# Node features on chip and one edge column of 25 picked by ScalarE, in a two-layer graph network kernel

**Profile.** The page is one execution under the profiler, slowest core; times in us unless marked ns, Lnnn a source line. Parts: engine busy times, 40 slices in busy tenths (PEclk is TensorE's granted clock), DMA queues, the critical chain, the costliest instruction groups (busy, mean ns, idle before and its releaser), DMA issues.

```text
span 8213.7 us, 57566 instructions
## 1 busy us (share of the span) xinstructions
PE 3532.1 (43%) x12882; PEld 2254.6 (27%) x12882; DVE 2882.1 (35%) x7095; ACT 335.4 (4%) x1142; POOL 6144.3 (75%) x6504
## 2 busy tenths in 40 slices
PE   5444444444444444444633333343433334333333
PEld 4233332333333233333522222222222222222222
DVE  5444444444444444444312222222222222222222
ACT  1000000000000000000000000000000000000000
POOL 6777777777777777777777777777777777777776
PEclk9666666666666666666656666666666666666665
DMA  4333333333333333333433333333333333333334
GB/s 133 91 95 90 94 90 94 94 91 94 90 94 90 94 95 91 94 90 92 112 98 96 90 94 90 94 91 92 96 90 94 90 94 92 92 96 90 94 84 123
DMA packets 339701, 777.03 MB, mean 95 GB/s; under 512 B 151720, under 2 KB 164476, under 8 KB 307676
## 3 DMA queue, kind: packets, MB, share of 16 engines
q0 software_dynamic: 206528, 317.64, 18.5%
q1 hardware_dynamic: 121168, 436.86, 14.4%
q10 hardware_dynamic: 11852, 21.15, 0.8%
HBM read 443.78 MB, written 331.40 MB: 94 GB/s over the span
## 4 chain that ended last, share of the span: by engine, by line
POOL 72%; issue 24%; DMA 2%; PE 1%; DVE 1%; POOLq 0%; ACT 0%; SPq 0%; DVEq 0%; ACTq 0%
POOL rows L385 70%; POOL node_in L417 1%; DMA node_in<-run_rows,end_ids 1%; PE bank L461 0%; DVE run L936 0%; PE bank L544 0%; PE bank L546 0%; DMA msg_table<-msg_out 0%; DVE hot L913 0%; PE spare_bank L512 0%; DVE hot L916 0%; POOLq L77 0%; DMA rows<-in_x 0%; DVE node_in L814 0%; DMA run_rows<-run 0%
## 5 line engine op out<-in xcount | busy, mean ns | idle before, releaser
L385 POOL DMA_INDIRECT rows<-msg_table,ids x6250 | 5917.0, 947 | 1930.5 <-issue 1916.4
L936 DVE SCALAR_TENSOR_TENSOR run<-run,pen,bank 128x96 f32<-128x96 f32 x6250 | 1968.1, 315 | 5055.5 <-PE bank L546 4842.9
L544 PE MATMUL bank<-w_blocks,attr_t 128*128 128x384 f32 (+1 forms) x3500 | 1694.4, 571 | 3618.5 <-DMA rows<-msg_table,ids 3385.5
L544 PEld LDWEIGHTS bank<-w_blocks,attr_t 128*128 128x128 f32 (+1 forms) x3500 | 769.6, 234 | 4264.8 <-issue 3835.5
L546 PE MATMUL bank<-rows,ident 128*128 128x384 f32 (+1 forms) x3500 | 1576.0, 536 | 0.0
L546 PEld LDWEIGHTS bank<-rows,ident 128*128 128x128 f32 x3500 | 771.6, 226 | 581.6 <-issue 288.6
L512 PE MATMUL spare_bank<-hot 128*125 128x100 bf16 x3125 | 361.9, 308 | 866.6 <-DVE hot L916 866.6
L512 PEld LDWEIGHTS spare_bank<-hot 128*125 128x125 bf16 x3125 | 341.7, 227 | 902.5 <-DVE hot L916 902.1
L703 ACT COPY attr_t<-turn_a 128x512 f32<-128x512 f32 x250 | 146.5, 586 | 7476.6 <-PE turn_a L525 7476.6
L913 DVE TENSOR_TENSOR hot<-iota_bank,node_p 128x3125 bf16<-128x3125 f32 x125 | 426.2, 3409 | 5.9 <-issue 3.9
L916 DVE TENSOR_TENSOR hot<-iota_bank,node_j 128x2500 bf16<-128x2500 f32 x125 | 343.9, 2751 | 0.0
(11 more groups left out here) (93 smaller groups left out, 465.2 us busy)
## 6 DMA issues: line engine op xcount, KB each, us to landing
run_rows<-run SPq DMA_DIRECT2D x248, 1200.0 KB, 4.5
attr<-in_edge_attr SPq DMA_DIRECT2D x250, 400.0 KB, 3.3
rows<-msg_table,ids POOLq DMA_INDIRECT x6250, 2.5
msg_table<-msg_out ACTq DMA_DIRECT2D x40, 234.4 KB
root_t<-turned_rows SPq DMA_DIRECT2D x40, 234.4 KB, 3.3
turned_rows<-hot SPq DMA_DIRECT2D x20, 234.4 KB
turned_rows<-hot ACTq DMA_DIRECT2D x20, 234.4 KB
out<-msg_out ACTq DMA_DIRECT2D x20, 234.4 KB
```

The source lines that it names most:

```text
L385: pool.indirect_dma_start(out=rows[:, c, t * D:(t + 1) * D], out_offset=None, in_=table, in_offset=bass.IndirectOffsetOnAxis(ap=ids[:, c, ...
L544: pe.matmul(to, attr_t[0:n * DE, c, g * P:(g + 1) * P], w_blocks[layer][0:n * DE, 0:n * D], start=True, stop=False)
L936: dve.scalar_tensor_tensor(out=run[:, c, t * D:(t + 1) * D], in0=was, scalar=pen[:, c, t:t + 1], in1=bank[BANK_OF[g]][:, s * D:(s + 1) * D ...
```

**Timings so far.**

| what | value |
|---|---|
| time, median of 3 | 8221.04 us (8202.98 to 8221.91) |
| the profiled execution: its own time, not listed apart; the three timed ones | 8202.98, 8221.04, 8221.91 us |
| the profiled execution: its span | 8213.7 us |
| POOL busy | 6144.3 us (75%), 6504 instructions |
| PE busy | 3532.1 us (43%) |
| DVE busy | 2882.1 us (35%) |
| ACT busy | 335.4 us (4%), 1142 instructions |
| chain that ended last | POOL 72%, issue 24%, DMA 2%, PE 1%, DVE 1% |

**Computes.**

```python
def conv(x, src, dst, edge_attr, W_msg, W_edge, W_root, b):
    msg = x[src] @ W_msg + edge_attr @ W_edge
    agg = segment_max(msg, dst, num_segments=N)
    agg = where(isneginf(agg), 0.0, agg)
    return agg + x @ W_root + b

h = maximum(layernorm(x), 0.0)
c1 = leaky_relu(conv(h, src, dst, edge_attr, W1_msg, W1_edge, W1_root, b1))
c2 = leaky_relu(conv(c1, src, dst, edge_attr, W2_msg, W2_edge, W2_root, b2))
out = x + c2
```

**Change tried.** The node features are kept in SBUF, transposed, as `feat_t` (96 partitions and a row of ones, 12500 columns); the stores and loads of `turned_rows` are gone, and PE reads the features of a node group from `feat_t` in steps of 100 columns. In an edge pass POOL gathers 24 of a chunk's 25 columns. For the 25th, SP loads its 128 source numbers into one partition; ScalarE loads them into 32 registers at a time and copies for each the column of `feat_t` that it names to `pick_t`, half of them ahead of its attribute copies and half behind; PE multiplies `pick_t` by `W_msg` into the same PSUM columns. The rings hold 3 chunks (41 rounds of 3 and one of 2) instead of 5, and PE's node passes are unrolled.

```diff
-RING = 5
-STEPS = EPP // (T * RING)
+RING = 3
+CHUNKS = EPP // T
+FULL, LEFT = divmod(CHUNKS, RING)
+LAST = LEFT - 1
+PICKED = 1
+TG = T - PICKED
+BATCH = 32
...
-        turned_rows = [nc.dram_tensor(f"turned_rows{l}", (NG, D, GT * NP), F32).ap() for l in range(2)]
...
+        src_columns = src.rearrange("(p k t) -> k t p", p=P, t=T)
...
-        root_t = sb("root_t", [D + 1, NR, GT * NP])
-
-        node_t = hot[0:D, 0:2 * NR * GT * NP].bitcast(F32).rearrange("p (b n) -> p b n", b=NR)
+
+        feat_t = sb("feat_t", [D + 1, N])
+        feat_by_tile = feat_t[:, :].rearrange("d (p n) -> d n p", n=NODES)
+        picks = sb("picks", [1, RING, PICKED * P], I32)
+        pick_t = sb("pick_t", [D, RING, PICKED * P])
...
             def ids_loads(ph, i, c):
...
+                wait_slot(sp, ph.picked, k - RING + 1)
+                with nc.allow_non_contiguous_dma(reason="one column of src on one partition"):
+                    sp.dma_start(picks[:, c, :].rearrange("o (a p) -> o a p", p=P),
+                                 src_columns[bass.ds(k, 1), TG:T, :]).then_inc(ph.picks_loaded[c], 16)
...
-                        for t in range(T):
+                        for t in range(TG):
                             pool.indirect_dma_start(
...
-                    mm = pe.matmul(bank[b % 2][0:NP, j * D:(j + 1) * D], node_t[:, b, j * NP:(j + 1) * NP],
+                    mm = pe.matmul(bank[b % 2][0:NP, j * D:(j + 1) * D],
+                                   feat_by_tile[0:D, GT * q + j, :],
                                    w_msgs[layer][:, :], start=True, stop=True)
...
-                            mm = pe.matmul(to, ident[:, :], rows[:, c, t * D:(t + n) * D], start=False, stop=True)
+                            if rest:
+                                mm = pe.matmul(to[:, 0:rest * D], ident[:, :], rows[:, c, t * D:(t + rest) * D],
+                                               start=False, stop=True)
+                            for u in range(max(t, TG), t + n):
+                                if u == TG:
+                                    pe.wait_ge(ph.picked, k + 1)
+                                mm = pe.matmul(to[:, (u - t) * D:(u - t + 1) * D],
+                                               pick_t[:, c, (u - TG) * P:(u - TG + 1) * P], w_msgs[layer][:, :],
+                                               start=False, stop=True)
...
-                    act.activation(node_t[:, b, at * NP:(at + tiles) * NP], turn[b % 2][n][0:D, 0:tiles * NP],
+                    act.activation(feat_by_tile[0:D, bass.ds(GT * q + at, tiles), :],
+                                   turn[b % 2][n][0:D, 0:tiles * NP].rearrange("d (s p) -> d s p", p=NP),
                                    ACT.Relu if ph is norm else ACT.Copy).then_inc(ph.copied, 1)
...
+            ids_of = [act.alloc_register(f"pick{n}") for n in range(BATCH)]
+
+            def pick(ph, c, first, last):
+
+                for at in range(first, last, BATCH):
+                    act.load(ids_of, picks[0:1, c, at:at + BATCH])
+                    for n in range(BATCH):
+                        node = act.snap(ids_of[n], min_val=0, max_val=N - 1)
+                        ins = act.copy(pick_t[:, c, at + n:at + n + 1], feat_t[0:D, bass.ds(node, 1)])
+                return ins
+
+            def edge_pass(ph, turned, setup=None):
+                def step(i, slots=RING):
+                    for c in range(slots):
                         k = RING * i + c
+
+                        wait_slot(act, ph.msg_ready, NQ * (k - RING + 1))
+                        act.wait_ge(ph.picks_loaded[c], 16 * (i + 1))
+                        apart(act)
+                        pick(ph, c, 0, PICKED * P // 2)
...
                         act.wait_ge(ph.turned, 2 * k + 1)
                         act.copy(attr_t[:, c, 0:4 * P], turn_a[:, 0:4 * P]).then_inc(ph.copied, 1)
                         act.wait_ge(ph.turned, 2 * k + 2)
                         act.copy(attr_t[:, c, 4 * P:(NQ - 1) * P], turn_b[:, 0:(NQ - 5) * P]).then_inc(ph.copied, 1)
                         act.copy(attr_t[0:DE, c, (NQ - 1) * P:NQ * P], turn_b[0:DE, (NQ - 5) * P:(NQ - 4) * P]
                                  ).then_inc(ph.copied, 1)
-
+                        pick(ph, c, PICKED * P // 2, PICKED * P).then_inc(ph.picked, 1)
```

More of the change, by code:

```diff
@@ L87 @@
 assert NP * NODES == N and NG * GT == NODES and sum(TP_BANKS) == GT and NR % 2 == 0 and NSTEPS * NR == NG
-assert P * EPP == E and STEPS * RING * T == EPP and len(BANK_OF) == NQ and T % 4 == 1
+assert P * EPP == E and CHUNKS * T == EPP and LEFT > 0 and len(BANK_OF) == NQ and T % 4 == 1 and P % BATCH == 0
 def build(nc, x, src, dst, edge_attr, w_msg, w_edge, w_root, bias, out):
@@ L141, in build @@
         pen = sb("pen", [P, RING, T])
-        x_in = rows[0:NP, 0:NR, 0:GT * D]
+        x_in = rows[0:NP, :, :].rearrange("p c n -> p (c n)")[:, 0:NR * GT * D].rearrange("p (b n) -> p b n", b=NR)
         node_in = sb("node_in", [P, NR, GT * D])
         msg_out = sb("msg_out", [NP, NR, GT * D])
-        root_t = sb("root_t", [D + 1, NR, GT * NP])
-        node_t = hot[0:D, 0:2 * NR * GT * NP].bitcast(F32).rearrange("p (b n) -> p b n", b=NR)
+        feat_t = sb("feat_t", [D + 1, N])
+        feat_by_tile = feat_t[:, :].rearrange("d (p n) -> d n p", n=NODES)
+        picks = sb("picks", [1, RING, PICKED * P], I32)
+        pick_t = sb("pick_t", [D, RING, PICKED * P])
         end_ids = sb("end_ids", [P, NR, GT], I32)
@@ L166, in build @@
         seam_max = sb("seam_max", [P, D])
-        dst_i = run[:, 0:2, :].rearrange("p c n -> p (c n)")[:, 0:EPP].bitcast(I32)
-        dst_f = run[:, 2:4, :].rearrange("p c n -> p (c n)")[:, 0:EPP]
-        tmp_f = run[:, 2:5, :].rearrange("p c n -> p (c n)")[:, EPP:2 * EPP]
+        run_flat = run[:, :, :].rearrange("p c n -> p (c n)")
+        dst_i = run_flat[:, 0:EPP].bitcast(I32)
+        dst_f = run_flat[:, 0:EPP]
+        tmp_f = run_flat[:, EPP:2 * EPP]
         bank = [ps(f"bank{i}") for i in range(max(BANK_OF) + 1)]
@@ L197, in __init__ @@
                 if gathers:
-                    s.loaded = sems(name + "_loaded", NR)
                     s.ids_made = sem(name + "_ids_made")
@@ L212, in __init__ @@
                 s.attr_loaded, s.ids_loaded = sems(name + "_attr_loaded", RING), sems(name + "_ids_loaded", RING)
+                s.picks_loaded, s.picked = sems(name + "_picks_loaded", RING), sem(name + "_picked")
                 s.gathered, s.stored = sems(name + "_gathered", RING), sems(name + "_stored", RING)
@@ L231, in gathered_by @@
         def gathered_by(ph, last, c, t):
[L234 to L240, removed]
+            return ph.last_gathered[t // 4] if last and c == LAST else ph.gathered[c]
         def store_msg_rows(engine, ph, layer, it, b):
@@ L264, in load_x, with norm_loads @@
                     sp.dma_start(to[part, :], x_groups[part, NR * it + b, :]).then_inc(x_loaded[b], 16)
-            def norm_loads(it, stores):
+            def norm_loads(it):
                 for b in range(NR):
@@ L272, in norm_loads @@
                     load_x(x_in[:, b, :], it, b)
-                    if stores:
-                        store_turned(sp, norm, 0, it - 1, b)
             def ids_loads(ph, i, c):
-                wait_slot(sp, ph.gathered[c], 16 * T * i)
-                sp.dma_start(ids[:, c, :], src_chunks[:, RING * i + c, :]).then_inc(ph.ids_loaded[c], 16)
+                k = RING * i + c
+                wait_slot(sp, ph.gathered[c], 16 * TG * i)
+                sp.dma_start(ids[:, c, :], src_chunks[:, k, :]).then_inc(ph.ids_loaded[c], 16)
+                wait_slot(sp, ph.picked, k - RING + 1)
+                with nc.allow_non_contiguous_dma(reason="one column of src on one partition"):
+                    sp.dma_start(picks[:, c, :].rearrange("o (a p) -> o a p", p=P),
+                                 src_columns[bass.ds(k, 1), TG:T, :]).then_inc(ph.picks_loaded[c], 16)
             def attr_loads(ph, i, c):
@@ L293, in edge_pass, with step @@
                     attr_loads(ph, 0, c)
-                with sp.Fori(1, STEPS) as i:
-                    for c in range(RING):
+                def step(i, slots):
+                    for c in range(slots):
                         ids_loads(ph, i, c)
@@ L298, in edge_pass, with x_loads @@
                         edge_store(ph, i - 1, c)
[L299 to L305, removed]
+                with sp.Fori(1, FULL) as i:
+                    step(i, RING)
+                step(FULL, LEFT)
+                for c in range(LEFT, RING):
+                    edge_store(ph, FULL - 1, c)
+                for c in range(LAST):
+                    edge_store(ph, FULL, c)
+                edge_store(ph, FULL, LAST, 0, TAIL)
+                edge_store(ph, FULL, LAST, TAIL, T)
+            def x_loads():
                 def loads(it):
                     for b in range(NR):
[L308 to L315, removed]
```

(113 more changed lines are left out.)

**Effect.** Run time went down by 3.8%.

The changed kernel takes 7906.48 us (median of 4 runs, 7905.36 to 7908.76), the kernel before 8221.48 us in the same comparison (8202.98 to 8224.86). The ratio is 0.962, with a 95% interval of 0.9606 to 0.9634: faster by 315 us. The profiled execution took 7905.36 us, its span is 7903.6 us.

A forecast was written before the change was run, and what follows sets the result against it. It took POOL's gathers, 1.25 us each, to bound both edge passes; 8221 - 313 (250 gathers less) - 10 (stores of turned rows) = 7898, rounded to 7900 us, with a range of 7850 to 8700 us.

The forecast's parts named there:

- the stores of turned rows: Norm and middle passes: these stores go; ScalarE waited 9.3 us for them at one line, so 10 us saved.
- The first term: Edge passes: one POOL gather of 25 goes, 250 in all at 1.25 us each, saving 313 us if POOL stays last.
- The rings of 3: Should cost nothing: a slot is free about 11 us after its last gather, with two chunks of some 30 us ahead.
- The work fits into ScalarE's slack: Edge-pass copies and register loads fit POOL's new 30 us period, leaving 2 to 9 us for loads and address arithmetic.
- the bound of 20 to 27 us for the 128 copies: ScalarE's added copies per chunk: between 128 x 0.16 = 20 us and 128 x 0.21 = 27 us.
- The way to slower: ScalarE's chunk doesn't fit: 0.25 us per copy with register work gives 33.2 us, 3.2 over POOL's; 8700 us in all.
- The chance of slower: Whole kernel: probability 0.37 of a slower time, beside 0.60 for faster and 0.03 for within 0.3%.

**Why the prediction was right.**

The forecast was 7900 us, from 250 gathers less at 1.25 us (313 us) and 10 us for the stores of turned rows. Measured: 7906 us, 315 us less. The first term is the gain; the second is not there, and that the sum came within 6 us all the same is partly the spread of the kernel before, whose four runs took 8203 to 8224.9 us. Point by point:

**Main cause: POOL's indirect gathers alone set the length of a chunk, and there are 250 fewer.** With all 25 columns gathered again and nothing picked, the rest of the change kept, the kernel took 8203 us beside 8208 us for the kernel before on the same chip. With 24 gathered and nothing picked it took 7892 us there. The 310.6 us between them are 1.24 us for each of 250 gathers; read off POOL's row of the profile, (busy + issue) / count, it had been 1.25. The two edge passes of the changed kernel gained 153.0 and 153.1 us. The forecast took the distance between two of ScalarE's attribute copies, 30.99 us, for 25 gathers; a chunk of the second edge pass took (3903.5 + 1.25) / 125 = 31.2 us, and the sum did not use the 30.99.

**The stores of turned rows (10 us expected).** This term was mis-sized: by the spans, the stretches outside the edge passes gained 4 us, and the kernel with 25 columns gathered, which keeps all the rest of the change, was 4.7 us faster than the kernel before by the medians, with an interval (ratio 0.9985 to 1.0005) that holds no change. ScalarE's waits of 9.3 us for those stores had not been the last ones. All three of them lie in the middle pass, and there the stretch between the last gather of one edge pass and the first of the next is 156.7 us before and 156.9 us after. The change also has a price in the node passes that the forecast did not name: ScalarE's writes of the turned features last longer into `feat_t` than into the buffer before, 34.0 us in all before and 59.8 us after. Here are the first of these groups before and after; no run isolates what this costs.

```profile
L634 ACT ACTIVATE hot<-spare_bank 96x375 f32<-96x375 f32 x20 | 9.6, 479 | 30.5 <-DMA msg_table<-msg_out 14.6 <-PE spare_bank L447 14.2 <-PE iota_bank L447 1.7
L638 ACT ACTIVATE feat_t<-spare_bank 96x375 f32 (+1 forms) x20 | 16.8, 841 | 16.8 <-PE spare_bank L448 10.3 <-PE iota_bank L448 6.4
```

**The rings of 3 cost nothing.** POOL's idle time between gathers is still issue time, 1842.0 of 1855.4 us, and the other 13.5 us are one wait ahead of an edge pass; it never waits for a slot of the ring.

**The work fits into ScalarE's slack.** That it would fit was right, but by more than was foreseen, since the bound of 20 to 27 us for the 128 copies was too high. It took the duration of a small copy, or the distance behind a copy of 128 columns, as the distance between two copies of one column. They start 0.099 us apart, though each lasts 191 ns, so 128 take 12.7 us. The four register loads, left open in the forecast, take some 1.9 us each, 7.6 us in all. With copies at the upper bound these loads would not have fitted: 27 + 7.6 + 1.2 = 35.8 us against 30.0. They fitted because a copy was cheaper than any row had shown, and in that part the forecast was lucky. ScalarE is taken up for 23.1 us of a 30.0 us chunk and waits for PE for 6.9 us. The Trainium skill, "ScalarE: Activation LUTs", section "What ACT_TABLE_LOAD costs", states that back-to-back ACTIVATEs overlap by about 93 ns; the trace agrees for these copies, 191 - 99 = 92 ns.

**The way to slower was real, but between 32 and 64 picks away.** It was to be 0.25 us for a pick with its register work, and 8700 us. A pick costs 0.161 us from one batch of 32 to the next, and 0.171 us with the turn of the loop. With 160 picks a chunk instead of 128 the kernel took 7895 us, beside 7892 us with none on the same chip and some 7896 us for the change itself, worked out from its ratio of 0.962. With 192 it was 9010 us (one run), since ScalarE's chunk was then 34.5 us and POOL's gathers filled only 30.0. So the slack was worth between 32 and 64 picks with their loads, and a second whole column of 128 picks would be far beyond it. The chance of slower, 0.37, stood for a price that the trace before did not hold.

**What to carry to other kernels.**

Where one engine's instructions set the period, take the price of one from its row as (busy + issue) / count and multiply by the instructions removed; here that gave 313 us where 310.6 were measured, and the traffic and the buffers around them came to 4.7 us by the medians, which is within the noise. Work moved to an idle engine was nearly free up to the wait that its rows showed, here 6.9 us a chunk; past it the excess came back in every chunk (4.5 us, 1115 us in all) and passed through the ring to the engine that had been the bound. A wait for a transfer is worth something only if it ends last: the 9.3 us of them in the middle pass left its length as it was. Price many small instructions by the distance of their starts, not by their duration.

**What the runs showed of the hardware.**

A load of 32 registers from SBUF on ScalarE took 1.96 us, 0.061 us a register. The row has the shortest, median and longest in ns; the gap that it leaves between two batches of copies is 1.90 us.

```profile
L702 ACTq TENSOR_LOAD <-picks x1000: 1938/1961/3443, 93.6 to 7740.6; - x167
```

The Trainium skill, "Runtime: NRT & Kernel Launch", section "Instruction fetch mechanics", states about 200 ns for each register of such a load. The page speaks of loads from HBM; the loads here read SBUF and took less than a third of that.

ScalarE pays once per turn of its long loop, whose body is three chunks. The first batch (a register load and its 32 copies) behind the turn came after a gap of 4.67 us with 128 picks a chunk, 4.74 us with 160 and 7.35 us with 192; elsewhere a chunk's first batch has 2.09 us. Here are the rows behind the turn with 160 and with 192 picks (the first one's gap is that of the turn, though the view puts it down to PE):

```profile
5079.26 2.27 ACT L706 COPY pick_t<-feat_t 96x1 f32 x22 [4.74 <-PE bank L544]
...
5077.54 3.27 ACT L706 COPY pick_t<-feat_t 96x1 f32 x32 [7.35 <-issue]
```

The chain of the run with 192 picks takes that last gap apart (start, duration, what): 2.40 us from the loop's end until the next instruction, and a register load that took 4.64 us instead of 1.96.

```profile
5070.13 2.40 issue
5072.53 0.06 ACTq L735
5072.73 0.06 issue
5072.79 4.64 ACTq L703
```

From the branch of the loop to the next instruction it is 2.4 to 2.5 us (median) with 128, 160 and 192 picks alike, so this part did not grow with the body. The long load, over 3 us, stands behind 79 of the 81 branches with 192 picks, and behind one of 81 with 128 or 160. The instruction queue carried more with each batch (packets, MB, share of 16 engines). With no picks, 128, 160 and 192:

```profile
q14 instruction: 19, 0.16, 0.0%
q14 instruction: 714, 5.85, 0.2%
q14 instruction: 840, 6.87, 0.3%
q14 instruction: 964, 7.90, 0.3%
```

The packets grow with the copies that are run, 126 and 124 for each 8000 more. That fits a loop body, each copy with an instruction of the sequencer beside it, that is fetched anew in every round; that the fetch makes the gap was not isolated by a run. The same section of that page says that a taken branch to a target outside the fetched window forces a fetch before execution goes on. By that rule the part of the gap that stays the same would be such a stall, and the queue's packets agree. Why the load behind the turn is longer with 192 picks stays open.
